# Two layer norms applied by VectorE as (x - mean) * inv, and the first norm's statistics taken in turns 0 to 7

## The edit

Both norms are applied on VectorE, each with two tensor_scalar operations that subtract the mean and multiply by the inverse root; the shift and the four activations on ScalarE are gone. The statistics of the first norm no longer run with step 0 of each turn: turns 0 to 7 take those of 1, 1, 2, 2, 2, 2, 3 and 3 batches, with one aggregation and one addition of epsilon for each batch. Mean, variance and the input of the root have buffers for all of them. GpSimd's code is the same.

```diff
+STATS = ((0,), (1,), (2, 3), (4, 5), (6, 7), (8, 9), (10, 11, 12), (13, 14, 15))
+ROOT_TURNS = BATCHES + STEPS
...
-        st1 = sb("st1", [P, T, 6])
+        st1 = sb("st1", [P, 3, T, 6])
...
-        mean_var = sb("mean_var", [P, RING, 2 * T, 2])
-        nrm = sb("nrm", [P, RING, NRM])
+        mean_var1 = sb("mean_var1", [P, BATCHES, T, 2])
+        mean_var2 = sb("mean_var2", [P, RING, T, 2])
+        nrm = sb("nrm", [P, ROOT_TURNS, NRM])
...
 # ScalarE, turn
-                if t.live(2) or t.live(7):
-                    sc.wait_ge(shift_done, t.b(1))
-                if t.live(2):
-                    for n in range(T):
-                        nc.scalar.activation(xn[:, s % PAIR, n, :], x_sb[...], ACT.Identity, scale=inv[...], bias=shift[...]).then_inc(xn_done, 1)
...
-                if t.live(7):
-                    if not (isinstance(b, int) and b < PAIR):
-                        sc.wait_ge(h2_step, b - PAIR + 2)
-                    for n in range(T):
-                        nc.scalar.activation(xn2[:, s % PAIR, n, :], x2_sb[:, s, n, :], ACT.Identity, scale=inv[...], bias=shift[...]).then_inc(xn2_done, 1)
...
 # VectorE, turn, before root(0)
-                if t.live(1) or t.live(6):
-                    if t.live(1):
-                        dve.wait_ge(ln1_step, 2 * t.b(1) + 2)
-                    if t.live(6):
-                        dve.wait_ge(ln2_step, 2 * t.b(6) + 2)
-                    last = nc.vector.tensor_scalar(nrm[:, ti, 0:2 * T], mean_var[:, ti, :, 1], LN_EPS, None, ALU.add)
-                if t.live(0):
-                    nc.vector.bn_stats(st1[:, 0, :], x_sb[:, bass.ds(b0, 1), 0, :]...)
+                if t.live(6):
+                    dve.wait_ge(ln2_step, 2 * b6 + 2)
+                    nc.vector.tensor_scalar(nrm_i[:, LN2_LO:LN2_LO + T], mean_var2[:, ti, :, 1], LN_EPS, None, ALU.add).then_inc(ln2_nrm_done, 1)
...
 # VectorE, before root(4)
-                if t.live(0):
-                    nc.vector.bn_stats(st1[:, 1, :], x_sb[:, bass.ds(b0, 1), 1, :]...).then_inc(ln1_step, 1)
+                for k, b in enumerate(stats):
+                    if b in X_FIRST:
+                        dve.wait_ge(x_loaded[X_FIRST.index(b)], 16)
+                    nc.vector.bn_stats(st1[:, k, 0, :], x_sb[:, b, 0, :])
+                    nc.vector.bn_stats(st1[:, k, 1, :], x_sb[:, b, 1, :]).then_inc(ln1_stats, 1)
...
 # VectorE, before root(6)
-                if t.live(0):
-                    wait_apart(dve, ln1_step, 2 * b0 + 1, dve_passed)
-                    for n in range(T):
-                        aggr = nc.vector.bn_aggr(mean_var[:, tn, n, :], st1[:, n, :])
-                    aggr.then_inc(ln1_step, 1)
+                for k, b in enumerate(stats):
+                    dve.wait_ge(ln1_stats, b + 1)
+                    for n in range(T):
+                        aggr = nc.vector.bn_aggr(mean_var1[:, b, n, :], st1[:, k, n, :])
+                    aggr.then_inc(ln1_aggr, 1)
+                    dve.wait_ge(ln1_aggr, b + 1)
+                    nc.vector.tensor_scalar(nrm[:, b + 1, LN1_LO:LN1_LO + T], mean_var1[:, b, :, 1], LN_EPS, None, ALU.add).then_inc(ln1_done, 1)
...
 # VectorE, after root(7) and the reciprocal
-                if rooted:
+                if t.live(1):
                     dve.wait_ge(root_step, ROOT_LINKS * i)
-                    nc.vector.scalar_tensor_tensor(out=shift[:, ti, :], in0=mean_var[:, ti, :, 0], scalar=-1.0, in1=inv[:, ti, 0:2 * T], ...)
+                    if not (isinstance(b1, int) and b1 < PAIR):
+                        dve.wait_ge(xnT_ready, b1 - PAIR + 1)
+                    for n in range(T):
+                        nc.vector.tensor_scalar(xn[:, s1 % PAIR, n, :], x_sb[...], mean_var1[...], inv[...], ALU.subtract, ALU.mult).then_inc(xn_done, 1)
                 if t.live(5):
                     nc.vector.bn_stats(st2[:, 1, :], x2_sb[:, s5, 1, :]).then_inc(ln2_step, 1)
                 if t.live(8):
                     nc.vector.tensor_reduce(row_no[:, s8, :], place1[:, :, :], AX.X, ALU.add).then_inc(row_no_done, 1)
+                if t.live(6):
+                    dve.wait_ge(root_step, ROOT_LINKS * i)
+                    if not (isinstance(b6, int) and b6 < PAIR):
+                        dve.wait_ge(xn2T_ready, b6 - PAIR + 1)
+                        dve.wait_ge(h2_step, b6 - PAIR + 2)
+                    for n in range(T):
+                        nc.vector.tensor_scalar(xn2[:, s6 % PAIR, n, :], x2_sb[:, s6, n, :], mean_var2[...], inv[...], ALU.subtract, ALU.mult).then_inc(xn2_done, 1)
                 if t.live(4):
                     # gated = att_sb * gain
```

More of the change, by code:

```diff
@@ L178, in adaln_block @@
         inv = sb("inv", [P, RING, NRM])
-        shift = sb("shift", [P, RING, 2 * T])
         xn = sb("xn", [P, PAIR, T, D])
@@ L276, in adaln_block @@
         mod_ready, mod_step, mod_done = sem("mod_ready"), sem("mod_step"), sem("mod_done")
-        ln1_step, ln2_step, ss_done = sem("ln1_step"), sem("ln2_step"), sem("ss_done")
-        nrm_done, root_step, shift_done = sem("nrm_done"), sem("root_step"), sem("shift_done")
+        ln1_stats, ln1_done, ln2_step, ss_done = sem("ln1_stats"), sem("ln1_done"), sem("ln2_step"), sem("ss_done")
+        ln1_aggr = sem("ln1_aggr")
+        ln2_nrm_done, head_nrm_done, root_step = sem("ln2_nrm_done"), sem("head_nrm_done"), sem("root_step")
         xn_done, xnT_ready, hT_done = sem("xn_done"), sem("xnT_ready"), sem("hT_done")
@@ L556, in turn @@
             def turn(t):
-                ip = (t.slot(0) - 1) % RING
-                if t.live(2) or t.live(7):
-                    sc.wait_ge(shift_done, t.b(1))
-                if t.live(2):
-                    b, s = t.b(2), t.slot(2)
-                    for n in range(T):
-                        nc.scalar.activation(xn[:, s % PAIR, n, :], x_sb[:, bass.ds(b, 1), n, :].rearrange("p o d -> p (o d)"), ACT.Identity,
-                                             scale=inv[:, ip, LN1_LO + n:LN1_LO + n + 1],
-                                             bias=shift[:, ip, LN1_LO + n:LN1_LO + n + 1]).then_inc(xn_done, 1)
                 if t.live(3):
@@ L582, in turn @@
                                          bias=modT[:, 0, bass.ds(b, 1)]).then_inc(hT_done, 1)
-                if t.live(7):
-                    b, s = t.b(7), t.slot(7)
-                    if not (isinstance(b, int) and b < PAIR):
-                        sc.wait_ge(h2_step, b - PAIR + 2)
-                    for n in range(T):
-                        nc.scalar.activation(xn2[:, s % PAIR, n, :], x2_sb[:, s, n, :], ACT.Identity,
-                                             scale=inv[:, ip, LN2_LO + n:LN2_LO + n + 1],
-                                             bias=shift[:, ip, LN2_LO + n:LN2_LO + n + 1]).then_inc(xn2_done, 1)
                 for j in range(TRI):
@@ L641, in _ @@
             nc.vector.memset(nrm[:, :, :], 1.0)
-            nc.vector.memset(mean_var[:, :, :, :], 0.0)
             nc.vector.memset(skip[:, 0:EARLY], 0.0)
@@ L708, in root @@
                     if link == 0:
-                        dve.wait_ge(nrm_done, i)
+                        if t.live(1):
+                            dve.wait_ge(ln1_done, b1 + 1)
+                        if t.live(4):
+                            dve.wait_ge(head_nrm_done, b4 + 1)
+                        if t.live(6):
+                            dve.wait_ge(ln2_nrm_done, b6 + 1)
                     else:
@@ L713, in root @@
                     if link == 0:
-                        ins = nc.vector.tensor_scalar(bits(to), bits(nrm[:, ti, :]), -0.5, float(ROOT_SEED), ALU.mult, ALU.add)
+                        ins = nc.vector.tensor_scalar(bits(to), bits(nrm_i), -0.5, float(ROOT_SEED), ALU.mult, ALU.add)
                     elif link in (1, 4):
@@ L717, in root @@
                     elif link == 2:
-                        ins = nc.vector.scalar_tensor_tensor(out=err[:, :], in0=err[:, :], scalar=-3.0 / 16, in1=nrm[:, ti, :], op0=ALU.mult, op1=ALU.mult)
+                        ins = nc.vector.scalar_tensor_tensor(out=err[:, :], in0=err[:, :], scalar=-3.0 / 16, in1=nrm_i, op0=ALU.mult, op1=ALU.mult)
                     elif link == 3:
@@ L722, in root @@
                     elif link == 5:
-                        ins = nc.vector.scalar_tensor_tensor(out=err[:, :], in0=err[:, :], scalar=64.0 / 9, in1=nrm[:, ti, :], op0=ALU.mult, op1=ALU.mult)
+                        ins = nc.vector.scalar_tensor_tensor(out=err[:, :], in0=err[:, :], scalar=64.0 / 9, in1=nrm_i, op0=ALU.mult, op1=ALU.mult)
                     elif link == 6:
@@ L729, in root @@
                     ins.then_inc(root_step, 1)
-                (b0, b3, b4, b5, b8), (s3, s4, s5, s8) = (t.b(n) for n in (0, 3, 4, 5, 8)), (t.slot(n) for n in (3, 4, 5, 8))
+                (b1, b3, b4, b5, b6, b8) = (t.b(n) for n in (1, 3, 4, 5, 6, 8))
+                (s1, s3, s4, s5, s6, s8) = (t.slot(n) for n in (1, 3, 4, 5, 6, 8))
```

(41 more changed lines are left out.)

## The program it belongs to

```python
def _layernorm(x, axis=-1, eps=1e-05):
    m = jnp.mean(x, axis=axis, keepdims=True)
    v = jnp.var(x, axis=axis, keepdims=True)
    return (x - m) / jnp.sqrt(v + eps)

h = _layernorm(x) * (1 + ca) + sa
x = x + ga * attention(h)      # relu(q), relu(k), v, silu(u); kv = k^T v; out = rms_norm(q kv) * u; out Wo^T
h = _layernorm(x) * (1 + cb) + sb
x = x + gb * moe(h)            # top-1 of 8 experts, gelu, weighted by the softmax probability
```

## Baseline

| | before |
|---|---|
| time, median of 3 runs | 231.83 us |
| span of the profiled execution | 231.7 us |
| VectorE busy in the span | 141.2 us (61%) |
| ScalarE busy | 138.6 us (60%) |
| GpSimd busy | 144.2 us (62%) |
| TensorE matmuls busy | 184.7 us (80%) |
| mean granted TensorE clock | 0.895 |
| chain of waits, by engine | PE 49%, DVE 19%, issue 9%, DMA 9%, POOL 5%, ACT 4% |

### Profiler output for the unedited kernel

One profiled execution on the slowest core, in us unless ns is written; L12 is line 12 of the kernel. 1 busy time (PEld: TensorE's weight loads), 2 busy tenths in 40 slices (PEclk: granted clock), 3 DMA queues, 4 the chain that ended last, 5 costly groups with the idle time before them and its releaser, 6 DMA issues.

```text
span 231.7 us, 6167 instructions
## 1 busy us (share of the span) xinstructions
PE 184.7 (80%) x1279; PEld 156.0 (67%) x1280; DVE 141.2 (61%) x812; ACT 138.6 (60%) x445; POOL 144.2 (62%) x169
## 2 busy tenths in 40 slices
PE   1888109999976999998875359999999999999910
PEld 1445008677755777777664249999989999999800
DVE  1776015889957599999999973675343443444300
ACT  2345403898883788899764437665666665666600
POOL 7260081145628667788777584888777777887850
PEclk9999755999995899999977557999999999999985
DMA  5458974159982223353363876247775565533200
GB/s 173 138 134 134 250 271 149 32 208 340 274 144 78 84 72 91 88 93 106 103 87 101 109 214 175 68 38 125 129 128 115 94 101 93 79 34 26 23 1 0
DMA packets 32408, 27.24 MB, mean 118 GB/s; under 512 B 3768, under 2 KB 29936, under 8 KB 32384
## 3 DMA queue, kind: packets, MB, share of 16 engines
q1 hardware_dynamic: 24624, 19.45, 35.2%
q0 software_dynamic: 7472, 7.39, 16.8%
q10 hardware_dynamic: 288, 0.13, 0.2%
HBM read 17.44 MB, written 9.97 MB: 118 GB/s over the span
## 4 chain that ended last, share of the span: by engine, by line
PE 49%; DVE 19%; issue 9%; DMA 9%; POOL 5%; ACT 4%; DVEq 1%; POOLq 0%; SPq 0%; ACTq 0%
PE ps L1021 16%; PE ps L1032 14%; DMA modB<-mod_rows 6%; PE ps L1069 3%; PE ps L1049 3%; PE ps L1061 2%; PE ps L1058 2%; PE ps L1008 2%; POOL wo_gate L457 2%; ACT xn L563 2%; DMA wmod_sb<-in_L_wmod_dram 2%; DVE shift L842 2%; POOL out_dram L465 2%; DVE top_no L768 1%; DVE place L822 1%
## 5 line engine op out<-in xcount | busy, mean ns | idle before, releaser
L465 POOL DMA_INDIRECT out_dram<-res,dst_no x39 | 61.0, 1565 | 16.1 <-issue 13.3
L545 ACT ACTIVATE actT<-ps,b1T 128x128 f32<-128x128 f32 x156 | 44.7, 367 | 26.5 <-PE ps L1021 25.4
L504 POOL DMA_INDIRECT row_table<-rows,row_no x32 | 32.1, 1002 | 20.1 <-DVE row_no L849 12.7
L1021 PE MATMUL ps<-tT,w_tile 128*128 128x128 f32 x312 | 43.1, 284 | 0.5 <-DVE w_tile L917 0.4
L1032 PE MATMUL ps<-w_sb,actT 128*128 x312 | 42.1, 278 | 0.5 <-DVE res L927 0.5
L1021 PEld LDWEIGHTS ps<-tT,w_tile 128*128 128x128 f32 x312 | 39.6, 199 | 1.3 <-issue 1.0
L1032 PEld LDWEIGHTS ps<-w_sb,actT 128*128 128x128 f32 x312 | 38.0, 192 | 1.1 <-issue 0.9
L917 DVE COPY w_tile<-w_sb 128x512 f32 x36 | 15.8, 438 | 16.6 <-issue 15.1
L475 POOL TENSOR_TENSOR gain<-silu_u,inv 128x256 f32<-128x256 f32 x16 | 10.1, 630 | 24.0 <-DVE inv L728 23.9
L925 DVE TENSOR_TENSOR dst_no<-got,skip 128x1 uint32<-128x1 f32 x39 | 6.2, 159 | 25.1 <-PE ps L1034 21.8
L1111 PE MATMUL ps<-ident,gated 128*128 128x128 f32 x32 | 7.6, 323 | 17.0 <-DVE gated L854 16.4
(11 more groups left out here) (179 smaller groups left out, 443.8 us busy)
## 6 DMA issues: line engine op xcount, KB each, us to landing
got<-row_table SPq DMA_DIRECT2D x39, 129.0 KB, 2.3
modB<-mod_rows SPq DMA_DIRECT2D x1, 2048.0 KB, 20.7
out_dram<-x_sb SPq DMA_DIRECT2D x16, 128.0 KB, 2.2
rows<-mod_rows SPq DMA_DIRECT2D x16, 128.0 KB, 5.4
w_sb<-in_L_ffn_w_dram SPq DMA_DIRECT2D x1, 2048.0 KB, 11.0
w_sb<-in_L_ffn_w_dram SPq DMA_DIRECT2D x4, 512.0 KB, 11.7
row_table<-got POOLq DMA_DIRECT2D x4, 258.0 KB, 13.3
modB<-mod_rows SPq DMA_DIRECT2D x1, 1024.0 KB, 14.7
```

Source lines behind the costliest of these rows:

```text
L465: nc.gpsimd.indirect_dma_start(out=out_rows, out_offset=bass.IndirectOffsetOnAxis(ap=dst_no[:, s:s + 1], axis=0), in_=res[:, s, :], in_off ...
L504: nc.gpsimd.indirect_dma_start(out=table, out_offset=bass.IndirectOffsetOnAxis(ap=row_no[:, s, n:n + 1], axis=0), in_=rows[:, s, n, :].bit ...
L545: last = nc.scalar.activation(actT[:, s, ch * P:(ch + 1) * P], hid_ps[:, k % PAIR, ch * P:(ch + 1) * P], ACT.Gelu, bias=b1T[:, bass.ds(e * ...
L1021: last = nc.tensor.matmul(hid_ps[:, k % PAIR, ch * P:(ch + 1) * P], w1_tile[:, s, ch * P:(ch + 1) * P], tT[:, s, :], start=True, stop=True)
```

## Timing with the edit

The kernel now needs 4.8% more time.

The changed kernel took 243.3 us (median of 4 runs, 241.0 to 245.15), where the kernel before took 231.9 us in the same comparison. The ratio is 1.048, with a 95% interval of 1.039 to 1.057, so the change made the kernel slower by about 11 us. One run of the changed kernel, the one of 245.15 us, was in a slower state of the chip and does not enter the ratio.

What follows compares the result with a forecast made beforehand. VectorE's work in each turn was taken as the bound: 0.80 + 0.15 - 0.68 = 0.27 us less per turn, about 2.2 us over eight turns. With turns 5 to 7 charged, 231.8 - 2.2 + 1.4 = 231.0 us, range 226.5 to 236.0.

Steps and rivals of the forecast that it cites:

- VectorE is nearly full in the middle of the token stage and sets the turn: Middle of the token stage: VectorE is busy 19.13 of the 20 us from 80 to 100, so its work counts.
- A pass costs 0.17 us: Four new VectorE passes of 128 columns a turn: 0.17 us each, 0.68 in all, from 0.28 for 256 columns.
- the 0.25 us that I had allowed for a collision: Second norm's passes in each turn: they meet GpSimd's next operation and lose some 0.25 us.
- The shift saves 0.15 us: VectorE's dropped shift, 0.41 us and mostly waiting: 0.15 us saved a turn, as the first new pass inherits the wait.
- Turns 8 to 15 get 0.80 us shorter by the statistics that leave them: Turns 8 to 15: VectorE loses two statistics passes and their aggregation, 0.28 + 0.28 + 0.24 = 0.80 us a turn.
- A freer ScalarE returns about 0.25 us a turn: Each turn: relieved ScalarE returns some 0.25 us of VectorE's idle time, about what the second norm's passes lose to GpSimd.
- Turns 5 to 7 cost 1.4 us: Turns 5 to 7: statistics of eight batches instead of three, 4.0 us more, mostly absorbed; 1.4 us charged.
- The last turns come out even: Last turns: they gain two passes and lose no statistics, set against ScalarE's saving, so no net change.
- The stated way to the slower side: Every new pass waits out a GpSimd operation: some 0.5 us in each of 14 turns, near 238 us; slower-by-over-1% chance 0.27.

## Review

### Why the prediction was wrong

The prediction was 231.0 us, range 226.5 to 236.0; the kernel took 243.3 us.

Some words first. A turn is one round of the token stage's pipeline; the root chain is the eight dependent small VectorE operations in it, from the first link to the last; the gated product is the last large VectorE operation of a turn. What an operation costs "in line" is the time from its start to the start of the next one. An ordinary turn is the median of turns 9 to 15 in a profile: 5.68 us before, 6.48 us after.

The main cause of the slowdown is that the four normalising passes a turn run on the engine that already set the length of the turn. They take 1.30 us of VectorE's line and the shift that they replace took 0.34, so the part between the root chain and the gated product grew by 0.96 us in each ordinary turn. With the application of the norms alone moved to VectorE the kernel took 243.19 us (ratio 1.057 to the kernel before) and its ordinary turn 6.56 us. With GpSimd's two modulating operations cut to 8 columns in both kernels, the changed one was still 11.0 us slower.

The second cause is the packing of the statistics: turns 5 to 7 took 5.9 us more in the changed kernel. With the statistics alone moved the kernel took 232.62 us (ratio 1.009), but this total hides a loss, as the kernel before stalls for 5.5 us and that one does not. With the stalls taken out of the profiles, up to turn 19 the passes alone cost 6.3 us, the packing alone 4.9 us, and both together 14.8 us. These three are sums of rows and not runs.

Step by step:

- **VectorE is nearly full in the middle of the token stage and sets the turn.** Right in the main: the 0.96 us of added passes came through into the turn. Some waits for TensorE stand between its operations, as said below.
- **A pass costs 0.17 us, scaled from a 0.28 us pass over 256 columns and 16 partitions.** Mis-sized. A pass over 128 columns with two per-partition scalars takes 0.25 to 0.26 us in line with GpSimd's operations cut to 8 columns (a pair 0.50 to 0.53 us). A shorter pass was not a cheaper one, and the trace of the kernel before had a row that hinted at it: a pass over 128 columns, also on 16 partitions but with a result of TensorE as its source, lasted 0.27 us, about as long as the one over 256.

```profile
11.68 0.27 DVE L951 TENSOR_SCALAR mod_rows_sb<-ps 16x128 f32<-16x128 f32 x1
```

  With the 0.25 us that I had allowed for a collision, the forecast had 0.93 us a turn, and the trace has 1.30. The Trainium skill, VectorE: DVE Perf Modes, section "The TRN2 errata — SBUF-src ops pay a fixed extra latency per instruction", says that VectorE's operations on SBUF sources pay a fixed cost per instruction, which counts for more the smaller the operand is. Its formula would give about 127 ns for 128 float32 columns at double rate, an estimate, which is half of what the trace shows; the same section says that the formula is too low and puts the measured fixed part at about 150 cycles, which would give some 220 ns, also an estimate, and the trace is above that as well: a single pass lasted 0.33 us in it, and the next operation started after 0.25.
- **The shift saves 0.15 us, as the first pass inherits its wait.** Too little: it took 0.34 us in line. In a kernel that kept the shift and added the four passes, last link to gated product was 3.28 us, and 2.78 us without the shift, so its removal is worth 0.50 us in this place.
- **Turns 8 to 15 get 0.80 us shorter by the statistics that leave them.** This is the step that failed most: 0.16 us came back (0.25 in the chain less 0.09 ahead of it), 0.64 us a turn less than forecast. It added durations of operations that stood in gaps. The links of the root chain depend on each other, and what stands between two of them is partly free. Take two of these links from the timeline of the kernel before, with the aggregation between them, and the same two after:

```profile
87.82 0.18 DVE L724 SCALAR_TENSOR_TENSOR err<-err,nrm 128x36 f32<-128x36 f32 x1
87.96 0.25 DVE L805 BATCH_NORM_AGGREGATE mean_var<-st 128x2 f32<-128x6 f32 x2
88.13 0.17 DVE L726 SCALAR_TENSOR_TENSOR err<-err 128x36 f32<-128x36 f32 x1
```

```profile
99.22 0.18 DVE L714 SCALAR_TENSOR_TENSOR err<-err,nrm 128x36 f32<-128x36 f32 x1
99.44 0.20 DVE L716 SCALAR_TENSOR_TENSOR err<-err 128x36 f32<-128x36 f32 x1
```

  The two links start 0.31 us apart with the aggregation between them and 0.22 us apart with nothing. So taking out 0.25 us of work gave 0.09. Over the whole chain the gain is 0.25 us (2.44 to 2.19), and 0.09 us are lost ahead of it (0.94 to 1.03), where a small VectorE operation now meets GpSimd's scatter. Nor does the gain in the chain reach the next step directly. The first operation behind the chain (place) needs a result of TensorE, which comes 1.91 us behind VectorE's silu product, in the median of turns 9 to 15, in the kernel before as in the changed one; so with the chain done earlier, the wait from its last link to place grew from 0.30 to 0.55 us. That this part did not grow as a whole is due to a smaller collision with GpSimd just behind it. The check on the step is the kernel with the application moved and the statistics left in each turn: its turn lasted 6.56 us against 6.48. This also explains why VectorE is less busy than before from 80 to 100 us (18.00 us of 20) and yet sets the pace: of its 2.0 idle us, 1.1 are waits for TensorE at place, and the rest are mostly gaps between links.
- **A freer ScalarE returns about 0.25 us a turn.** Nothing shows that it did. With the four passes added and ScalarE not relieved, the root chain took 2.45 us, as in the kernel before. In the kernel before, VectorE waited for ScalarE 2.5 us in total from 40 to 130 us, and not at all from 79 to 102 us.
- **Turns 5 to 7 cost 1.4 us.** They cost 3.4 us with the statistics alone moved and 5.9 us in the full change. Between the first and the last link of these three turns 5.8 us were added, 1.75 us of it by waiting for the load of the last eight batches. The other 4.1 us are about the 5 x 0.80 that the forecast had for the five more batches, so it was the share taken to be hidden that failed. Moved alone, the statistics added 5.7 us to the chain and part of that was absorbed; with the passes in the same turns nothing was.
- **The last turns come out even.** Turns 16 to 18 took 2.0 us more.
- **The stated way to the slower side**, 238 us because each pass waits for GpSimd, had the right sign and not the main mechanism. With GpSimd's two operations cut short the gap between the kernels was nearly the same (11.0 us for 11.4 to 12.1). The collisions are real, though, and make 0.3 of the 1.30 us: a pair moved the next operation by 0.65 us beside GpSimd and by 0.50 to 0.53 without it.

Per ordinary turn the forecast (0.27 us shorter) and the trace (0.80 longer) differ by 1.07 us: 0.64 for the statistics, 0.37 for the passes, 0.25 for ScalarE's relief, less 0.19 for the shift.

What was not foreseen at all is a stall of the kernel before in turns 10 and 11, 5.5 us above two ordinary turns, that the changed kernel does not have. It hid part of the loss. By the rows the balance is: longer turns 8 to 15 about +6.7 us, that stall gone -5.5, turns 5 to 7 +5.9, turns 16 to 18 +2.0, start +0.2, together, before rounding, +9.4 us between the two profiled spans. The cause of the stall stays open. Four of the eight kernels have one somewhere in turns 10 to 12: the kernel before, that kernel with GpSimd's operations cut, the one with the application alone moved, and the one with the first norm's application alone moved. All four have the statistics in every turn; of the kernels with packed statistics none stalls, but nor does the one that has them in every turn and computes the passes a second time. In the two with the longest stalls (7.2 and 7.7 us) there are stretches in which all engines are idle with nothing named that they wait for, and four packets of the instruction queue fall between 76 and 84 us. No run was made to isolate it, so it is not known whether the change removed the stall by moving the statistics or by chance.

### What to carry to other kernels

Before work is moved onto the engine that sets the turn, price it by the start of the operation behind it, in a row of the same kind and length; a duration scaled by columns misses the fixed part. Work that stands between dependent operations of a latency-bound chain is nearly free, and so is work ahead of a wait for another engine; taking it out saves nearly nothing. Subtract only what the spacing of the links and the next such wait leave. And when a change shifts many turns, look in the trace for a stall that exists on one side only: here it hid more than a third of the loss, and it made the two halves of the change look as if one of them cost all and the other nothing.

### What the runs showed of the hardware

- VectorE's passes over SBUF and GpSimd's operations shut each other out, and the one that starts first goes on. The second norm's pair took 0.73 us beside GpSimd's rows operation and 0.59 us without it. The gated product took 0.91 us instead of 0.41 when it started 0.10 us behind that operation, and ended 0.29 us behind its end. The Trainium skill, SBUF — State Buffer, section "Who interferes with whom", states this as an exclusive hold of a shared port pair, for copies and tensor_scalar in a two-port mode and for operations with two SBUF inputs against GpSimd's reads. By that rule, the trace agrees.
- The order of small operations decides how much is lost. The same pair of passes moved the next operation by 0.65 us where nothing stood ahead of it and by 0.96 us behind the shift, where GpSimd's next operation got in between the two passes (passes from 101.01 us, GpSimd from 101.24 to 101.96, the next VectorE operation at 101.97).
- GpSimd's scatter holds up a small pass too, but not over its whole length. In the kernel after, the 32-column pass over the sums of squares (nrm<-ss) started 0.68 us behind the start of a scatter in turn 14 and took 0.30 us, ending with it (97.28 and 97.30). In turn 17 it started 0.43 us behind the start of one and took 0.18 us, as without any. In the eight profiles, from 50 us on, the passes of this kind that started up to 0.53 us into a scatter of 1.00 us took 0.15 to 0.18 us, and those that started 0.55 us or more into one took 0.25 to 0.44 us and ended 0.01 to 0.02 us before it did.

```profile
96.30 1.00 POOL L507 DMA_INDIRECT row_table<-rows,row_no  x1 [0.60 <-POOL rows L498]
...
96.98 0.30 DVE L735 TENSOR_SCALAR nrm<-ss 128x32 f32 x1
...
116.10 1.00 POOL L507 DMA_INDIRECT row_table<-rows,row_no  x1 [1.26 <-DVE row_no L843]
116.53 0.18 DVE L735 TENSOR_SCALAR nrm<-ss 128x32 f32<-128x32 f32 x1
```
